# Attention inside a four-layer kernel: twelve split key tiles instead of eight, row sums by adding transfers

## The chip, the cores and the metric

The kernel runs on one core of a Trainium2 chip, as one program. The metric is the device time of one execution in microseconds (us), by the median of several executions. TensorE (PE) multiplies matrices into PSUM, with PEld for its weight loads; VectorE (DVE), ScalarE (ACT) and GpSimd (POOL) work on tiles; SyncE (SP) issues transfers; GpSimd can issue transfers too. Each engine works through its own queue in order and waits on semaphores where the program says so.

## The reference

Two layers of two parts each, on 2048 tokens of width 256 in fp32: a recurrent token mixer, a feed-forward part with low-rank experts, an attention with 16 heads of 128, and a feed-forward part with routed experts. Only the attention is touched:

```python
q = x @ (wq_codes * scales) + bq          # k and v in the same way; x is layer-normed
scores = einsum('bqhd,bkhd->bhqk', q, k) / sqrt(128)
attn = softmax(scores, axis=-1)
out = einsum('bhqk,bkhd->bqhd', attn, v).reshape(B, S, 16 * 128)
x = x + out @ (wo_codes * scales) + bo
```

## The kernel before

The attention (from line 1482) works through U = 64 query blocks: 16 heads by 4 blocks of 512 queries. The 2048 keys are 16 key tiles of 128, in 4 chunks of 4 tiles. A step is one chunk of one block, 256 steps and a few more; `divmod(s, 4)` gives the block u and the chunk c of a step, and a chunk that is scored in step s is shifted and exponentiated in step s + 5 (SUB) and multiplied with v in step s + 6 (PV). Scores lie with keys on partitions and queries along the row.

What each engine does in a step, in its own order:

- TensorE: `score` (12 products, three per key tile, into the four banks of psum_s); at c = 0 `turn_top`, four transposes of the block's maxima; at c = 1 the q projection of the next block (`project`, 12 products); in every fourth block a k projection for the next head; `weigh`, the value product of an earlier chunk into psum_o; at c = 0 `spread_top` (line 1760), which waits for VectorE's row maxima; output projections (`project_out`), half 0 at c = 3 and half 1 at c = 0; in some steps v projections of the next two heads. Projections, outputs and turned maxima share the two banks of psum_w in turn: a job waits (`claim`) until VectorE has taken the job two before it.
- ScalarE: `keep` (line 1847) copies half a chunk of scores, two key tiles, from PSUM to the probability tile; `exp` (1853) for the earlier chunk; `split_hi` (1861), the rounded high part of the split tiles; and the high parts of q, k, v and of the output.
- VectorE: `shift` (1929) subtracts the row maxima from two halves; `largest` (1940) takes the running maximum from PSUM, and frees the score bank; `row_max` (1948); low parts of q and k (1921) and of the output (1971); `sum_groups` and `invert_sums` for the sums of the softmax; `add` (1983) adds an output half to the tokens.
- GpSimd: `split_lo` (2079), the low part of the split tiles, and `add_up` (2103 to 2117), which adds up the exponentials of a chunk half by half and folds them at the block's end.
- SyncE: loads of weights, and `move_sums`, which takes the block's sums through HBM so that they come back one token per partition.

In `weigh` a key tile is either *split* (probabilities and v each as a high and a low float32r part, three products, by the helper `three`, lines 881 to 883) or *plain* (an fp32 product, line 1772, which the trace shows as two passes). `PAIRED = (2, 2, 2, 2)` makes two tiles of each chunk split, eight of 16. The probabilities lie in two buffers of 16 tiles, one for each of two blocks; a keep into a buffer waits until the value product and the sums of the block two before are done with the chunk. At the end of the stage VectorE adds up the last block's exponentials itself (`last_sums`, 2001), while GpSimd splits weights of the next part (`split_shared`, 2081).

## Time and profile before

| | |
|---|---|
| median of 3 runs | 2695.83 us (2695.45 to 2697.96) |
| profiled execution, its own time | 2695.6 us |
| its span | 2693.8 us, granted clock 0.988 |
| busy in the span | PE 95%, PEld 69%, DVE 80%, ACT 62%, POOL 81% |
| attention's keeps | 493.9 to 2419.1 us |

The page gives shares of the whole span; the attention's keeps stretch over 1925 us of it. An engine's busy time for TensorE comes with modelled ends, so lengths of products overlap; what a product costs is read from one start to the next. "Idle before" is the time for which an engine stood still just ahead of an instruction, with what ended it.

### The profile page before, as it was taken

To read this page: it belongs to the slowest core of one execution; us is meant where nothing else is said; L and a number is where in the kernel's file an instruction comes from. 1 tells how busy PE (TensorE), PEld (TensorE's weight loads), DVE (VectorE), ACT (ScalarE), POOL (GpSimd) and SP (SyncE) were. 2 spreads that over 40 slices of the span, in tenths; PEclk is the share of its full clock that TensorE was granted. 3 is DMA by queue.
4 is the path that set the end of the run, shared out by engine and by line. 5 is a ranking of instruction groups with operands and counts; after the bars stand their busy time and mean duration, and the time that the engine had idled before them with its cause. 6 is when DMAs were issued, how large, how long until landed. Compare 5 with 4: busy or idle time off the path is not lost. (4 is left out here: it accounts for less than half of the span.)

```text
span 2693.8 us, 32626 instructions
## 1 busy us (share of the span) xinstructions
PE 2562.2 (95%) x10837; PEld 1849.5 (69%) x10837; DVE 2153.8 (80%) x3080; ACT 1669.6 (62%) x1914; POOL 2180.4 (81%) x1109
## 2 busy tenths in 40 slices
PE   7986999799999999999999999999999999996998
PEld 2333776677777777777777777776777777764877
DVE  5767676588888888888888888888888888887365
ACT  2234232477767777776777677767767777775165
POOL 2543899299989998998899899889989998997466
PEclk9998999999999999999999999999999999998999
DMA  2002565100000000000000000000000000003721
GB/s 72 0 0 67 162 175 172 34 13 5 9 19 3 13 5 17 5 10 5 17 13 1 21 5 9 5 17 5 9 21 1 13 5 9 1 5 68 250 71 56
DMA packets 122488, 93.73 MB, mean 35 GB/s; under 512 B 55423, under 2 KB 110962, under 8 KB 122067
## 3 DMA queue, kind: packets, MB, share of 16 engines
q1 hardware_dynamic: 119346, 84.43, 11.1%
q0 software_dynamic: 2976, 7.22, 0.8%
q8 instruction: 89, 1.46, 0.2%
q14 instruction: 77, 0.62, 0.1%
HBM read 64.95 MB, written 27.56 MB: 34 GB/s over the span
## 5 line engine op out<-in xcount | busy, mean ns | idle before, releaser
L1940 DVE TENSOR_TENSOR at_top<-at_psum_s,at_top 128x512 f32<-128x512 f32 x960 | 662.0, 690 | 190.1 <-ACT at_prob L1847 166.9
L1847 ACT ACTIVATE at_prob<-at_psum_s 128x1024 f32<-128x1024 f32 x512 | 521.4, 1018 | 347.4 <-PE at_psum_s L883 347.4
L2079 POOL TENSOR_TENSOR at_p_lo<-at_prob,at_p_hi 128x1024 fp32r<-128x1024 f32 x256 | 616.3, 2408 | 4.7 <-PE at_psum_o L883 3.5
L1853 ACT ACTIVATE at_prob<-at_prob 128x1024 f32<-128x1024 f32 x512 | 538.5, 1052 | 109.0 <-DVE at_prob L1929 107.7
L1929 DVE TENSOR_TENSOR at_prob<-at_prob,at_psum_m 128x1024 f32<-128x1024 f32 x512 | 604.0, 1211 | 0.0
L2108 POOL TENSOR_TENSOR at_acc<-at_acc,at_prob 128x1024 f32<-128x1024 f32 x189 | 453.3, 2398 | 82.7 <-ACT at_prob L1853 71.1
L1772 PE MATMUL at_psum_o<-at_prob,at_v 128*128 128x512 f32 x1024 | 483.1, 594 | 7.6 <-issue 3.7
L2112 POOL TENSOR_TENSOR at_acc<-at_acc,at_prob 128x1024 f32<-128x1024 f32 x189 | 454.8, 2406 | 0.0
L881 PE MATMUL at_psum_s<-at_q_hi,sw_gate_up_hi 128*128 128x512 f32 x1024 | 402.6, 393 | 5.4 <-DVE sw_gate_up_lo L1921 5.4
L882 PE MATMUL at_psum_s<-at_q_lo,sw_gate_up_hi 128*128 128x512 f32 x1024 | 401.5, 392 | 0.0
L883 PE MATMUL at_psum_s<-at_q_hi,sw_gate_up_lo 128*128 128x512 f32 x1024 | 400.3, 391 | 0.0
L881 PE MATMUL at_psum_o<-at_p_hi,at_v_hi 128*128 128x512 f32 x512 | 294.1, 574 | 2.3 <-POOL at_p_lo L2079 2.1
L1772 PEld LDWEIGHTS at_psum_o<-at_prob,at_v 128*128 128x128 f32 x1024 | 188.6, 189 | 151.6 <-issue 124.2
L1861 ACT ACTIVATE at_p_hi<-at_prob 128x1024 fp32r<-128x1024 f32 x256 | 271.3, 1060 | 8.3
L2103 POOL TENSOR_TENSOR at_acc<-at_prob 128x1024 f32<-128x1024 f32 x63 | 151.4, 2403 | 122.8 <-ACT at_prob L1853 122.6
L881 PEld LDWEIGHTS at_psum_s<-at_q_hi,sw_gate_up_hi 128*128 128x128 f32 x1024 | 193.1, 189 | 43.1 <-DVE sw_gate_up_lo L1921 6.4
L883 PEld LDWEIGHTS at_psum_s<-at_q_hi,sw_gate_up_lo 128*128 128x128 f32 x1024 | 192.9, 188 | 42.9
L882 PEld LDWEIGHTS at_psum_s<-at_q_lo,sw_gate_up_hi 128*128 128x128 f32 x1024 | 193.1, 189 | 35.7
L883 PE MATMUL at_psum_o<-at_p_hi,at_v_lo 128*128 128x512 f32 x512 | 202.2, 395 | 0.0
L882 PE MATMUL at_psum_o<-at_p_lo,at_v_hi 128*128 128x512 f32 x512 | 199.7, 390 | 0.0
L881 PEld LDWEIGHTS at_psum_o<-at_p_hi,at_v_hi 128*128 128x128 f32 x512 | 96.6, 189 | 87.5 <-issue 51.5
L882 PEld LDWEIGHTS at_psum_o<-at_p_lo,at_v_hi 128*128 128x128 f32 x512 | 96.9, 189 | 62.7 <-issue 51.5
(348 smaller groups left out, 4602.9 us busy)
## 6 DMA issues: line engine op xcount, KB each, us to landing
ef_gate_up<-in_ef_gate_up SPq DMA_DIRECT2D x8, 1024.0 KB, 13.3
at_wq_split<-lf_pieces SPq DMA_DIRECT2D x8, 512.0 KB, 2.9
at_wk_split<-lf_pieces SPq DMA_DIRECT2D x8, 512.0 KB, 3.4
at_wv_split<-lf_pieces SPq DMA_DIRECT2D x8, 512.0 KB, 3.0
at_wo_split<-lf_pieces SPq DMA_DIRECT2D x8, 512.0 KB, 3.7
at_sum_rows<-at_group_sums SPq DMA_DIRECT2D x256, 2.0 KB, 1.5
ef_down<-in_ef_down SPq DMA_DIRECT2D x8, 512.0 KB, 12.6
ef_rows_in<-ef_zeros SPq DMA_DIRECT2D x23, 128.5 KB, 6.8
```

The lines of the kernel that those rows point to most:

```text
L881: nc.tensor.matmul(out, a_hi, b_hi, start=start, stop=False, **kw)
L882: nc.tensor.matmul(out, a_hi, b_lo, start=False, stop=False, **kw)
L883: return nc.tensor.matmul(out, a_lo, b_hi, start=False, stop=stop, **kw)
L1772: nc.tensor.matmul(psum_o[:], v[:, plain_at[kt], half], prob[u % 2][:, kt, :], start=(c == 0 and t == PAIRED[c]), stop=False)
L1847: nc.scalar.activation(pair(u, c, half), psum_s[:, 2 * half:2 * half + 2, :], ACT.Copy).then_inc(kept, 1)
L1853: nc.scalar.activation(part, part, ACT.Exp, scale=SCALE).then_inc(exp_done, 1)
L1861: nc.scalar.activation(p_hi[:, at:at + PAIRED[c], :], prob[u % 2][:, c * KPC:c * KPC + PAIRED[c], :], ACT.Copy).then_inc(p_hi_ready, 1)
L1929: nc.vector.tensor_tensor(part, part, psum_m[:].unsqueeze(1).to_broadcast([P, 2, BT]), ALU.subtract).then_inc(shifted, 1)
L1940: nc.vector.tensor_tensor(top[:, u % 2, :], psum_s[:, t, :], top[:, u % 2, :], ALU.max).then_inc(maxed, 1)
L2079: nc.gpsimd.tensor_tensor(p_lo[:, at, :], part, p_hi[:, at, :].bitcast(F32), ALU.subtract).then_inc(p_lo_ready, 1)
L2108: nc.gpsimd.tensor_tensor(acc2[:], acc2[:], pair(u, c, 0), ALU.add).then_inc(summed, 1)
L2112: nc.gpsimd.tensor_tensor(acc2[:], acc2[:], pair(u, c, 1), ALU.add).then_inc(summed, 1)
```

## The change

1. Split tiles: `PAIRED = 3`, three of each chunk's four tiles, twelve of 16. v has its high and low parts for twelve tiles. The rounded and the low parts of the probabilities lie in a ring of five tiles, written in pieces of one or two tiles (`pieces`), and TensorE frees them tile by tile.
2. The probabilities lie in a ring of seven chunks (28 tiles instead of 32).
3. Row sums: GpSimd no longer adds. SyncE copies the first chunk's halves into `sums` (`begin_sums`), GpSimd issues transfers that add the later halves there (`add_half`), and folds four tiles to one at the start of the next block (`fold`). A keep waits for the transfer that reads the chunk seven before it. A new wait of `add_half` is for the landing of the same half's transfer before.
4. The last block's sums are turned by TensorE (`turn_last_sums`) instead of going through HBM, and VectorE's `last_sums` is spread over three steps.
5. Orders: the q projection goes from c = 1 to c = 2, between scores and value product; both output halves go to c = 1; `sum_groups` goes to c = 3, ahead of the maxima; inversion and both additions go to c = 1. Some loads of weights move by a step or two.

The core of the diff:

```diff
-    STEPS = U * CH + 9
-
-    PAIRED = (2, 2, 2, 2)
-
-    PAIR_AT = (0, max(PAIRED[0::2]))
-    PAIR_ROOM = PAIR_AT[1] + max(PAIRED[1::2])
-    split_at = {kt: n for n, kt in enumerate(kt for kt in range(KT) if kt % KPC < PAIRED[kt // KPC])}
+    LAST_OUT = (U + 1) * CH + 3
+    STEPS = LAST_OUT + 2
+
+    CHUNK_RING, PAIRED, PAIR_RING = 7, 3, 5
+
+    def pieces(n):
+
+        at = PAIRED * n % PAIR_RING
+        return ((0, 2), (2, 1)) if at + 2 <= PAIR_RING else ((0, 1), (1, 1), (2, 1))
+
+    def pair_slots(n, t, count):
+        at = (PAIRED * n + t) % PAIR_RING
+        return slice(at, at + count)
+
+    split_at = {kt: n for n, kt in enumerate(kt for kt in range(KT) if kt % KPC < PAIRED)}
...
+    def outputs(u, c):
+
+        if u == U + 1 and c < 2:
+            return (c,)
+        return (0, 1) if c == 1 and 3 <= u <= U else ()
...
-        if c == 1 and u + 1 < U:
+        if c == 2 and u + 1 < U:
             job(("q", *divmod(u + 1, NB)))
         if s < 3:
             job(("k", 0, s + 1))
         if u % NB == NB - 1 and u < U - 1:
             job(("k", u // NB + 1, c))
-        if c == 3 and 2 <= u < U + 2:
-            job(("out", u - 2, 0))
-        if c == 0 and 3 <= u < U + 3:
-            job(("out", u - 3, 1))
+        for half in outputs(u, c):
+            job(("out", u - 3, half))
+        if (u, c) == (U + 1, 2):
+            job(("sum", U - 1))
+        if s >= LAST_OUT:
+            job(("out", U - 1, s - LAST_OUT))
...
-            p_hi, p_lo = (sb(f"at_p_{part}", [P, PAIR_ROOM, BT], F32R) for part in ("hi", "lo"))
-            prob = [sb(f"at_prob{j}", [P, KT, BT]) for j in range(2)]
+            p_hi, p_lo = (sb(f"at_p_{part}", [P, PAIR_RING, BT], F32R) for part in ("hi", "lo"))
+            prob = sb("at_prob", [P, CHUNK_RING, KPC, BT])
             top = sb("at_top", [P, 2, BT])
             row_top = sb("at_row_top", [P, KPC])
-            acc2 = sb("at_acc2", [P, 2, BT])
+            ones = top[:, 0, 0:P]
+            sums = sb("at_sums", [P, KPC, BT])
             acc = sb("at_acc", [P, BT])
+            bo = acc[:, 0:D]
...
-            halves = {key: n for n, key in enumerate(k for k in jobs if k[0] in "qk")}
-            first_rows = prob[1][:, 0:2, :].rearrange("p a n -> p (a n)").rearrange("p (j d) -> p j d", j=TPB)
+            halves = {key: n for n, key in enumerate(k for k in jobs if k[0] in "qk" or k[0] == "v" and k[2] in paired_jobs)}
...
+            def wait_sums(eng, u, c, half):
+                if c == 0:
+                    eng.wait_ge(sums_begun[half], 16 * (u + 1))
+                else:
+                    eng.wait_ge(sums_added[half], 16 * (u * (CH - 1) + c))
...
+                    def begin_sums(u):
+                        for half in range(2):
+                            sp.wait_ge(exp_done, 2 * u * CH + half + 1)
+                            if u >= 1:
+                                sp.wait_ge(folded, 2 * u - 1 + half)
+                            sp.dma_start(sums_half(half), pair(u, 0, half)).then_inc(sums_begun[half], 16)
+
                     def move_sums(u):
                         sp.wait_ge(row_sums, 4 * u + 2)
-                        if u >= 1:
-                            sp.wait_ge(token_sums_loaded, 16 * u)
                         to = sum_rows.rearrange("(a i) (g t) -> i a g t", a=4, g=4)
                         for g in range(4):
                             sp.dma_start(to[:, :, g, :], group_sums[bass.ts(g, 32), :].rearrange("i (a t) -> i a t", a=4)
-                                         ).then_inc(group_sums_stored, 16)
-                        sp.wait_ge(group_sums_stored, 64 * (u + 1))
+                                         ).then_inc(sums_moved, 16)
+                        sp.wait_ge(sums_moved, 80 * u + 64)
...
-                        if t == 9 and 1 <= h < NH:
+                        if t == 10 and 1 <= h < NH:
                             sp.wait_ge(w_ready, jobs["out", h * NB - 1, 1] + 1)
                             load_o(sp, h)
-                        if t == 10 and h + 1 < NH:
+                        if t == 12 and h + 1 < NH:
                             sp.wait_ge(w_ready, jobs["q", h, NB - 1] + 1)
                             load_qk(sp, 0, h + 1)
                         if (t == 7 and h == 0 or t == 9 and h % 2 == 0 and h >= 2) and h // 2 + 1 < NH // 2:
                             sp.wait_ge(w_ready, jobs["v", h // 2, KT // 2 - 1] + 1)
                             load_v(sp, h // 2 + 1)
+                        u, c = divmod(s - SUB, CH)
+                        if c == 0 and 0 <= u < U - 1:
+                            begin_sums(u)
                         u, c = divmod(s, CH)
-                        if c == 2 and 2 <= u < U + 2:
+                        if c == 3 and 2 <= u < U + 1:
...
-                        for t in range(PAIRED[c], KPC):
-                            pe.wait_ge(exp_done, 2 * (u * CH + c) + t // 2 + 1)
+                        n = u * CH + c
+                        for t in range(PAIRED, KPC):
+                            pe.wait_ge(exp_done, 2 * n + t // 2 + 1)
                             kt = c * KPC + t
-                            nc.tensor.matmul(psum_o[:], v[:, plain_at[kt], half], prob[u % 2][:, kt, :],
-                                             start=(c == 0 and t == PAIRED[c]), stop=False)
-                        pe.wait_ge(p_lo_ready, u * CH + c + 1)
-                        at = PAIR_AT[c % 2]
-                        for t in range(PAIRED[c]):
-                            kt = c * KPC + t
+                            nc.tensor.matmul(psum_o[:], v[:, plain_at[kt], half], prob[:, n % CHUNK_RING, t, :],
+                                             start=(c == 0 and t == PAIRED), stop=False)
+                        for t in range(PAIRED):
+                            pe.wait_ge(p_lo_ready, PAIRED * n + t + 1)
+                            kt, at = c * KPC + t, (PAIRED * n + t) % PAIR_RING
                             last = three(nc, psum_o[:], v_hi[:, split_at[kt], half], v_lo[:, split_at[kt], half],
-                                         p_hi[:, at + t, :], p_lo[:, at + t, :],
-                                         start=False, stop=(c == CH - 1 and t == PAIRED[c] - 1))
-                        last.then_inc(pv_done, 1)
+                                         p_hi[:, at, :], p_lo[:, at, :],
+                                         start=False, stop=(c == CH - 1 and t == PAIRED - 1))
+                            last.then_inc(pairs_weighed, 1)
...
-                        if c == 1 and u + 1 < U:
+                        if c == 2 and u + 1 < U:
                             project(0, *divmod(u + 1, NB))
                         if s < 3:
                             project(1, 0, s + 1)
                         if u % NB == NB - 1 and u < U - 1:
                             project(1, u // NB + 1, c)
-                        if c == 3 and u == U:
-                            project_out(u - 2, 0)
-                        if c == 0 and u == U + 1:
-                            project_out(u - 3, 1)
+                        if u == U + 1:
+                            for half in outputs(u, c):
+                                project_out(u - 3, half)
                         if 0 <= pu < U:
                             weigh(pu, pc)
                         if c == 0 and 1 <= u <= U:
                             spread_top(u - 1)
-                        if c == 3 and 2 <= u < U + 2 and u != U:
-                            project_out(u - 2, 0)
-                        if c == 0 and 3 <= u < U + 3 and u != U + 1:
-                            project_out(u - 3, 1)
+                        if u <= U:
+                            for half in outputs(u, c):
+                                project_out(u - 3, half)
+                        if (u, c) == (U + 1, 2):
+                            turn_last_sums()
+                        if s >= LAST_OUT:
+                            project_out(U - 1, s - LAST_OUT)
...
-                        if u >= 2 and half == 0:
-                            act.wait_ge(pv_done, (u - 2) * CH + c + 1)
-                            act.wait_ge(summed, ((u - 2) * CH + c + 1) * 2)
+                        old = u * CH + c - CHUNK_RING
+                        if old >= 0:
+                            if half == 0:
+                                act.wait_ge(pairs_weighed, PAIRED * (old + 1))
+                            wait_sums(act, *divmod(old, CH), half)
...
+                    def split_hi(u, c, t, count):
+                        n, m = u * CH + c, PAIRED * (u * CH + c) + t + count - 1
+                        act.wait_ge(exp_done, 2 * n + (t + count - 1) // 2 + 1)
+                        if m >= PAIR_RING:
+                            act.wait_ge(*pair_free(m - PAIR_RING))
+                        nc.scalar.activation(p_hi[:, pair_slots(n, t, count), :], prob[:, n % CHUNK_RING, t:t + count, :],
+                                             ACT.Copy).then_inc(p_hi_ready, count)
...
-                        if c == 2 and 2 <= u < U + 2:
-                            sum_groups(u - 2)
-                        if c == 3 and 2 <= u < U + 2:
-                            invert_sums(u - 2)
-                            add(u - 2, 0)
-                        if c == 0 and 3 <= u < U + 3:
+                        if c == 1 and 3 <= u < U + 2:
+                            invert_sums(u - 3)
+                            add(u - 3, 0)
                             add(u - 3, 1)
+                        if (u, c) == (U + 1, 2):
+                            invert_last_sums()
+                        if s >= LAST_OUT:
+                            add(U - 1, s - LAST_OUT)
...
+                    def split_lo(u, c, t, count):
+                        n, m = u * CH + c, PAIRED * (u * CH + c) + t + count - 1
+                        pool.wait_ge(p_hi_ready, m + 1)
+                        if m >= PAIR_RING:
+                            pool.wait_ge(*pair_free(m - PAIR_RING))
+                        at = pair_slots(n, t, count)
+                        nc.gpsimd.tensor_tensor(p_lo[:, at, :], prob[:, n % CHUNK_RING, t:t + count, :],
+                                                p_hi[:, at, :].bitcast(F32), ALU.subtract).then_inc(p_lo_ready, count)
...
+                    def add_half(u, c, half):
+                        pool.wait_ge(exp_done, 2 * (u * CH + c) + half + 1)
+                        wait_sums(pool, u, c - 1, half)
+                        pool.dma_start(sums_half(half), pair(u, c, half), accum_op=ALU.add
+                                       ).then_inc(sums_added[half], 16)
+
+                    def fold(u):
+                        for half in range(2):
+                            wait_sums(pool, u, CH - 1, half)
+                        nc.gpsimd.tensor_tensor(sums_half(1), sums_half(0), sums_half(1), ALU.add).then_inc(folded, 1)
+                        pool.wait_ge(folded, 2 * u + 1)
+                        if u >= 1:
+                            pool.wait_ge(row_sums, 4 * (u - 1) + 1)
+                        nc.gpsimd.tensor_tensor(acc[:], sums[:, 2, :], sums[:, 3, :], ALU.add).then_inc(folded, 1)
...
-                        if 0 <= eu < U - 1:
-                            add_up(eu, ec)
+                        if 0 <= eu < U:
+                            for half in range(2):
+                                if ec >= 1 and eu < U - 1 and half == 1:
+                                    add_half(eu, ec, 0)
+                                for t, count in pieces(s - SUB):
+                                    if (t >= 2) == half:
+                                        split_lo(eu, ec, t, count)
+                        if ec == 0 and 1 <= eu < U:
+                            fold(eu - 1)
+                        if ec >= 1 and 0 <= eu < U - 1:
+                            add_half(eu, ec, 1)
```

`pairs_weighed` counts split tiles, and `hi_ready` now also counts v's high parts. `invert_last_sums` is a reduction and a reciprocal on the turned sums.

## Rows read from the trace of the kernel before

**Rows 1.** The page's first part: each engine's busy us, share and instructions.

```profile
PE 2562.2 (95%) x10837; PEld 1849.5 (69%) x10837; DVE 2153.8 (80%) x3080; ACT 1669.6 (62%) x1914; POOL 2180.4 (81%) x1109
```

**Rows 2.** The keeps' line by source: durations (ns), first and last start (us).

```profile
L1847 ACT ACTIVATE at_prob<-at_psum_s x512: 1002/1027/1035, 493.9 to 2419.1; 128x1024 f32<-128x1024 f32 x171
```

**Rows 3.** Waits between 500 and 2410 us: total, times, longest.

```profile
DVE at_top L1940 <- ACT at_prob L1847: 165.4, 191, 2.8
...
PE at_psum_m L1760 <- DVE at_row_top L1948: 16.4, 18, 1.5
```

**Rows 4.** Groups by line and shape on GpSimd: busy us, mean ns, idle before.

```profile
L2079 POOL TENSOR_TENSOR at_p_lo<-at_prob,at_p_hi 128x1024 fp32r<-128x1024 f32 x256 | 616.3, 2408 | 4.7 <-PE at_psum_o L883 3.5 <-ACT at_p_hi L1861 1.1
...
L2117 POOL TENSOR_TENSOR at_acc<-at_acc 128x512 f32<-128x512 f32 x63 | 81.1, 1287 | 4.9
```

**Rows 5.** Order of time on TensorE, one block: start, length (us), line, tiles.

```profile
1374.41 0.40 PE L881 MATMUL at_psum_s<-at_q_hi,sw_gate_up_hi 128*128 128x512 f32 x1
...
1401.29 0.65 PE L1760 MATMUL at_psum_m<-ident,at_row_top 128*128 128x128 f32 x4 [0.76 <-DVE at_row_top L1948]
...
1402.49 0.40 PE L881 MATMUL at_psum_s<-at_q_hi,sw_gate_up_hi 128*128 128x512 f32 x1
...
1405.26 0.40 PE L881 MATMUL at_psum_w<-x_hi,at_w_hi 128*128 128x512 f32 x1
...
1406.65 1.88 PE L1772 MATMUL at_psum_o<-at_prob,at_v 128*128 128x512 f32 x4
...
1408.60 0.39 PE L882 MATMUL at_psum_o<-at_p_lo,at_v_hi 128*128 128x512 f32 x1
...
1409.75 0.39 PE L881 MATMUL at_psum_s<-at_q_hi,sw_gate_up_hi 128*128 128x512 f32 x1
```

**Rows 6.** Order of time on VectorE, then ScalarE, in the same block.

```profile
1400.56 0.68 DVE L1948 TENSOR_REDUCE at_row_top<-at_psum_w 128x4 f32<-128x512 f32 x1
...
1402.69 0.88 DVE L1983 SCALAR_TENSOR_TENSOR x_tok<-at_psum_w,at_rsum,x_tok 128x256 f32<-128x256 f32 x2
...
1408.18 1.42 DVE L1940 TENSOR_TENSOR at_top<-at_psum_s,at_top 128x512 f32<-128x512 f32 x2 [1.02 <-ACT at_prob L1847]
1409.70 0.75 DVE L1921 SCALAR_TENSOR_TENSOR at_q_lo<-at_psum_w,at_cols,at_q_hi 128x512 fp32r<-128x512 f32 x1
1410.37 1.21 DVE L1929 TENSOR_TENSOR at_prob<-at_prob,at_psum_m 128x1024 f32<-128x1024 f32 x1
...
1405.09 1.05 ACT L1853 ACTIVATE at_prob<-at_prob 128x1024 f32<-128x1024 f32 x1
...
1407.14 1.00 ACT L1847 ACTIVATE at_prob<-at_psum_s 128x1024 f32<-128x1024 f32 x1
...
1408.99 0.68 ACT L1838 ACTIVATE at_q_hi<-at_psum_w,at_cols 128x512 fp32r<-128x512 f32 x1
```

**Rows 7.** DMA issues: count, KB each, median us from issue to landing.

```profile
at_wq_split<-lf_pieces SPq DMA_DIRECT2D x8, 512.0 KB, 2.9
...
at_w_hi<-at_wq_split SPq DMA_DIRECT2D x16, 128.0 KB, 2.3
...
at_prob<-in_ef_shared_gate_up SPq DMA_DIRECT2D x1, 1024.0 KB, 5.5
...
ef_before<-ef_tokens,ef_row_ids POOLq DMA_INDIRECT x23, 2.9
```

**Rows 8.** Order of time on GpSimd in the last stage: its own DMA issues.

```profile
2601.80 2.92 POOL L2704 DMA_INDIRECT out_dram<-ef_result,ef_row_ids  x1 [0.91 <-DVE ef_row_ids L2651]
2605.03 1.04 POOL L2696 DMA_INDIRECT ef_before<-ef_tokens,ef_row_ids  x1 [0.31 <-issue]
```

**Rows 9.** Order of time at the stage's end: VectorE, then GpSimd.

```profile
2448.53 12.17 DVE L2012 TENSOR_TENSOR at_top<-at_top,at_prob 128x1024 f32<-128x1024 f32 x6
...
2468.67 1.66 DVE L1983 SCALAR_TENSOR_TENSOR x_tok<-at_psum_w,at_rsum,x_tok 128x256 f32<-128x256 f32 x4
...
2463.48 1.28 POOL L2094 TENSOR_TENSOR sw_gate_up_lo<-at_prob,sw_gate_up_hi 128x512 fp32r<-128x512 f32 x1
```

167 lines of the change are left out of this document (78 added, 89 removed).

## The prediction

> **What bounds the kernel now.** I read the shares of the whole run first, then the span of the attention stage, then the waits inside it, and last the order of time through one query block. The shares [rows 1] show TensorE busy 95% of the span and GpSimd and VectorE at 80%: one engine is nearly full, two are close behind. The keeps of line 1847 run from 493.9 to 2419.1 us, 512 of them in 64 query blocks [rows 2]: 1925.2 / 511 x 8 = 30.1 us a block, 71% of the span, so only this stage matters. In its waits [rows 3] TensorE loses little: 16.4 us in 18 waits for the row maxima before the spread of line 1760. VectorE waits 165 us for ScalarE's keeps.
>
> The order of time [rows 5] shows a block with no k or v projection. It takes 1402.49 - 1374.41 = 28.08 us. TensorE's work in it is 4 score groups of 2.77 (1402.49 to 1405.26), 4 value products of 3.10 (1406.65 to 1409.75), a q projection of 1.39, a spread with an output half behind it 1.20 (1401.29 to 1402.49), and the other half and the turn, about as much again: 27.3 us. The rest is about one wait at the spread. So TensorE bounds these blocks only just; the other candidate is a chain through two engines [rows 6]: shift 1.21 (DVE), exponential and high part 2.05 (1405.09 to 1407.14), keep of the second half 1.04 (ACT), two maxima 1.4 (DVE): 5.7 us a step, 22.8 a block. Behind the maxima stand an output addition 0.8 (0.88 with its end), the low part of q 0.67, the turned sums 1.36 (two operations estimated at the 0.68 of the row maximum) and two small operations with the other addition 1.2: 26.8 us, and some 1.3 us of waits for score halves make the 28.08. GpSimd is no freer: 4 low parts of 2.41, 7 additions of the same shape and a fold of 1.29 [rows 4] are 27.8 us.
>
> Blocks come in groups of eight (two heads). By the code two of eight carry k projections (5.6 us more on TensorE), three carry the eight v projections, three are bare.
>
> **The change part by part.** *A third split tile.* From 1406.65 to 1408.60 TensorE issues the four passes of two plain tiles and one split product, 1.95 us; from there to 1409.75 five split products, 1.15, so 0.23 each [rows 5]. A plain tile costs (1.95 - 0.23)/2 = 0.86, a split one 3 x 0.23 = 0.69. One tile of each chunk changes: 0.17 x 256 = **43.5 us** less on TensorE, 0.68 a block. ScalarE gets 512 more columns of high part a chunk, 0.6 to 0.68 (q's high part is one such copy [rows 6]), behind the second exponential; it has the room, but what is queued behind it comes later: q's and k's high parts, and so VectorE's low parts. In one chunk of five the ring of five slots cuts the pieces into three, about 0.1 more. The ring adds a wait: the third tile's high and low parts need the first split tile of the value product in the same step, done about 4.5 us after its scores begin (5.9 behind a projection); ScalarE comes to it at 6.6, so nothing.
>
> *Row sums.* GpSimd loses seven additions a block (16.9 us), and gets four low parts of one tile (1.29, the price of the 128x512 fold), one wide fold (2.4) and six accumulating transfers to issue. An issue from GpSimd is bounded by 1.04 and 2.92 us, plus 0.31 [rows 8]; I take 1.04, since the gather, like these transfers, has 128 rows, and the 2.92 of the scatter appears beside other VectorE work than the attention has. GpSimd then needs 14.8 + 3.7 + 6 x 1.35 = 26.6 us a block, as full as before. The transfers land in L us from issue. Nothing in the trace adds in a transfer. Lower end: 512 KB in 2.9 us, and GpSimd's 128 KB takes 0.6 longer than SP's 128 KB (2.9 against 2.3), so 3.5. Upper end: an addition that costs like a move of twice the bytes, 5.5 + 0.6 = 6.1 [rows 7]. I take 5.
>
> Placing a bare block queue by queue: GpSimd issues the addition of a half about 6.5 us after that of the chunk before, because it waits for ScalarE's high part between; the fold follows the last issue by about 5.2 us; a chunk's slot in the ring of seven is wanted 7 us after its addition is issued; the copy that begins the next sums lands about 0.6 us before the keep that needs its chunk, and that keep can be 1 us late before an exponential is. So L of 5 costs nothing, and **L of about 6.5 is the point from which every us counts**. SP's new wait (for the exponential and the fold) has only the sums' own moves behind it and the weight loads, which lead their use by a step or more: nothing.
>
> *Orders.* VectorE's tail behind the maxima in a bare block becomes: second step 0.4 + two additions 1.58; third step q's low part 0.67 after a wait of 0.65 for the longer ScalarE queue; fourth step about 0.5, as the turned sums now stand before the maxima, in VectorE's idle (1.02 before the maxima [rows 6]). 22.8 + 1.98 + 1.32 + 0.5 = 26.6, and 0 to 1.3 of waits for score halves: 26.6 to 27.9. Stepping through the block with the waits where they fall I get 27.4. That is 0.68 less than 28.08, just what TensorE saves: the three bare blocks keep their gain, but through VectorE and ScalarE, with a full us of TensorE idle. The q projection in the third step gives VectorE's low part of the output 1.39 us more before TensorE wants it.
>
> *New waits on TensorE.* Both output halves now stand in the second step, and the two banks of psum_w go round. In a k block the second half claims the bank of that step's k projection, which VectorE frees only after k's low part: second keep at 4.65 us after the scores begin, then 2.56 as q's now [rows 6] plus 0.65 and 0.7, about 8.6, where TensorE comes at 2.77 + 1.39 + 2.93 + 0.75 = 7.8. About 0.9 us, behind it the next step's scores; 15 blocks, 13.5 us. In the v block whose second step has two v projections, the first claims the bank of the first output half; its addition ends at 8.4 us, TensorE comes at 7.1: 1.3 us, 7 times, 9 us. Both are bounded by nothing (VectorE early) and by twice that. Together **22 us given back** (0 to 45).
>
> *End of the stage.* Now VectorE adds up the last block in 12.17 us after the last shifts, then waits for a round trip, and ends at 2470.33; GpSimd's last split ends at 2464.76 [rows 9]. After the change the sums are spread over the steps and turned on TensorE, so GpSimd's end decides: 5 us less (0 to 9).
>
> **Sum.** 43.5 - 22 + 5 = 26.5 from 2695.6 (the profiled execution; span 2693.8 and 1.8 around it; the median of the three is 2695.83): **2669 us**. With the unknown costs at their ends: 43.5 + 9 gives 2643, and 43.5 - 45 - 0 with the bare blocks at 27.9 (24 x 0.5 = 12) gives 2709. Its own range is 2643 to 2692, as all the bad ends together are unlikely.
>
> **Rivals.** *The transfers set the pace.* If L exceeds 6.5, the round of fold, copy and three additions is longer than the block: three L follow each other, so each us more costs 3 us in 62 blocks, less in the long ones, say 150 us. At L = 7 the time is 2669 + 75 = 2744, at 8 about 2890: slower. For it: the upper end of L is near the point, and GpSimd waits in order, so a late addition also holds the low parts behind it. Against it: nothing else moves data in this stage. The Trainium skill (Collectives: The Full Stack, "The bandwidth ceiling: the fold count and why AG ≠ RS ≠ AR") says that an adding transfer reads two sources and therefore runs at half the rate of a copy. By that rule L would be at the upper end, 6.1, the sum would stay at 2669 without a margin, and this rival would gain; no row of this trace adds in a transfer.
>
> *GpSimd becomes the bound.* With issues of 2.92 + 0.31 it needs 37.9 us a block against 30.1: 62 x 7.8 = 480 us, 3150. Against it: no such VectorE work stands beside them.
>
> *Nothing comes of it.* If the two-engine chain of bare blocks stays at 28 and the claims cost double, 43.5 - 16 - 45 + 5 leaves 2708, and half of that gives 2689 to 2701: no change. What speaks for it is that three queues are within 1.5 us of each other.
>
> **How the numbers follow.** A difference below 0.2% (5.4 us) can't be told from none. Forecast (faster) 0.63; no change 0.11; slower 0.26, of which 0.19 transfers, 0.04 GpSimd's issues, 0.03 the claims at their worst. The range runs from 2640 to 2745: some 0.04 is left out below, 0.15 above.
>
> **What would show it.** Right: value products of 2.93 us from start to start; bare blocks of about 27.4; waits of TensorE for the additions of line 1983 and k's low part at the claims, under 25 us together; additions by transfer landing in 4 to 6 us; the stage ended by GpSimd. Wrong: keeps on ScalarE or issues on GpSimd that wait for a transfer (the round sets the pace), an issue over 2 us, or value products that wait for low parts.

## The result, and the profile after

The changed kernel takes 2699.08 us (median of 20 runs, 2695.07 to 2702.9), the kernel before 2695.68 beside it: a ratio of 1.0015, 95% interval 1.0009 to 1.0021. The interval lies above 1 and, but for its upper end, inside the 0.2% below which the prediction counts no change; the forecast was 2669, faster. The profiled execution took 2695.07 us, the lowest of the 20, so the trace shows some 4 us less than the median; its span is 2693.3.

The page's first part shows that work did move. The columns are those of [rows 1].

```profile
PE 2541.2 (94%) x11097; PEld 1894.0 (70%) x11097; DVE 2145.2 (80%) x3110; ACT 1852.6 (69%) x2253; POOL 1940.9 (72%) x1416
```

TensorE is busy 21 us less, with modelled ends. ScalarE has 183 us more, GpSimd 240 less. So TensorE's saved time must have turned into waiting. (`sw_gate_up_hi` and `sw_gate_up_lo` are the high and low part of k here: the keys lie in tiles that later hold those weights.) The waits of the same stretch as [rows 3], after the change:

```profile
DVE at_top L1990 <- ACT at_prob L1895: 81.3, 105, 2.8
DVE at_q_lo L1969 <- ACT at_q_hi L1884: 58.0, 62, 1.5
...
PE at_psum_s L881 <- DVE at_top L1990: 26.3, 35, 0.9
...
PE at_psum_w L881 <- DVE sw_gate_up_lo L1969: 11.6, 15, 1.0
...
PE at_psum_w L881 <- DVE x_tok L2041: 9.6, 7, 1.4
...
PE at_psum_m L1796 <- DVE at_row_top L1998: 1.4, 1, 1.4
```

The wait at the spread (16.4 us in [rows 3]) has all but gone. Three waits of TensorE stand in its place: 26.3 us in which scores wait for VectorE's maxima, and 21.2 us (11.6 and 9.6) at the claims on psum_w, 15 for k's bank and 7 for an output's. And VectorE now waits 62 times, 58 us, for the high part of q.

One plain block (the 30th), in order of time on TensorE, as in [rows 5]: start, length, line, tiles.

```profile
1360.72 0.47 PE L881 MATMUL at_psum_s<-at_q_hi,sw_gate_up_hi 128*128 128x512 f32 x1 [0.79 <-DVE at_top L1990]
...
1374.69 0.40 PE L881 MATMUL at_psum_s<-at_q_hi,sw_gate_up_hi 128*128 128x512 f32 x1
...
1378.82 1.02 PE L1809 MATMUL at_psum_o<-at_prob,at_v 128*128 128x512 f32 x2
1381.76 0.39 PE L881 MATMUL at_psum_s<-at_q_hi,sw_gate_up_hi 128*128 128x512 f32 x1
...
1384.49 1.02 PE L1809 MATMUL at_psum_o<-at_prob,at_v 128*128 128x512 f32 x2
1388.39 0.47 PE L881 MATMUL at_psum_s<-at_q_hi,sw_gate_up_hi 128*128 128x512 f32 x1 [0.79 <-DVE at_top L1990]
```

In the third step the value product runs from 1378.82 to 1381.76: 2.94 us, 0.16 less than the 3.10 before. In the fourth it starts at 1384.49, and the next scores come 3.90 later, 0.96 late. The block lasts 27.67 us. What made the maxima late stands in the same block, on VectorE and then on ScalarE:

```profile
1381.11 1.42 DVE L1990 TENSOR_TENSOR at_top<-at_psum_s,at_top 128x512 f32<-128x512 f32 x2 [0.17 <-ACT at_prob L1895]
1383.30 0.75 DVE L1969 SCALAR_TENSOR_TENSOR at_q_lo<-at_psum_w,at_cols,at_q_hi 128x512 fp32r<-128x512 f32 x1 [0.77 <-ACT at_q_hi L1884]
1383.97 2.34 DVE L1977 TENSOR_TENSOR at_prob<-at_prob,at_psum_m 128x1024 f32<-128x1024 f32 x2
1386.23 0.70 DVE L2004 STREAM_TRANSPOSE at_top<-at_acc 128x512 f32<-128x512 f32 x1
1386.96 0.69 DVE L2008 TENSOR_REDUCE at_group_sums<-at_top 128x16 f32<-128x512 f32 x1
1387.57 2.93 DVE L1990 TENSOR_TENSOR at_top<-at_psum_s,at_top 128x512 f32<-128x512 f32 x4
...
1380.98 1.04 ACT L1901 ACTIVATE at_prob<-at_prob 128x1024 f32<-128x1024 f32 x1
1382.06 0.63 ACT L1908 ACTIVATE at_p_hi<-at_prob 128x512 fp32r<-128x512 f32 x1
1382.60 0.67 ACT L1884 ACTIVATE at_q_hi<-at_psum_w,at_cols 128x512 fp32r<-128x512 f32 x1
```

Read it backwards. The scores at 1388.39 want the first maximum of the step, which starts at 1387.57. VectorE has worked without a gap since 1383.30. There it stood for 0.77 us, for q's high part, and ScalarE came to that only after the third tile's new high part (0.63 us at 1382.06), although TensorE had gone on from q's products to the value product at 1378.82.

From one block's first scores to the next's, in us, medians over blocks 8 to 59, by the place in a group of eight. The last two columns are experiments told below:

| place | before | changed | q and k early | and values apart |
|---|---|---|---|---|
| 0 | 29.93 | 29.28 | 29.28 | 29.29 |
| 1 (two values in one step) | 34.95 | 35.20 | 35.18 | 33.72 |
| 2 | 28.49 | 28.82 | 27.95 | 27.95 |
| 3, 7 (k projections) | 32.62 | 33.25 | 32.38 | 32.39 |
| 4 | 27.06 | 27.36 | 26.45 | 26.46 |
| 5, 6 | 28.07 | 27.65 | 26.78 | 26.79 |

The transfers do what they should. First GpSimd's group of adding issues, then two rows of the list of DMA issues (KB each, median us from issue to landing):

```profile
L2166 POOL DMA_DIRECT2D at_sums<-at_prob x378 | 372.9, 987 | 13.7 <-DMA at_sums<-at_prob 6.9 <-issue 3.4 <-ACT at_p_hi L1908 1.9
```

```profile
at_sums<-at_prob POOLq DMA_DIRECT2D x378, 512.0 KB, 5.3
at_sums<-at_prob SPq DMA_DIRECT2D x126, 512.0 KB, 2.9
```

And the stage's end, GpSimd's last split and then VectorE, where [rows 9] had 2463.48 and 2468.67:

```profile
2466.86 1.26 POOL L2160 TENSOR_TENSOR sw_gate_up_lo<-at_prob,sw_gate_up_hi 128x512 fp32r<-128x512 f32 x1
```

```profile
2465.35 1.62 DVE L2041 SCALAR_TENSOR_TENSOR x_tok<-at_psum_w,at_rsum,x_tok 128x256 f32<-128x256 f32 x4
2471.47 1.41 DVE L85 BATCH_NORM_STATS2 bn_stats<-x_tok 128x6 f32<-128x256 f32 x4 [4.50 <-PEq L1686]
```

VectorE's last addition ends 3.4 us earlier than before, but GpSimd's last split 3.4 later, at 2468.12, and the next stage starts only 3.3 us behind that. The same statistics began at 2470.65 before. The last scores started at 2410.29, against 2413.00: 2.7 us gained up to there, 3.5 lost behind. And of the 2.7, 1.9 lie ahead of the attention, whose first scores start at 489.09 against 490.96: from first to last scores it takes 1921.2 us against 1922.0.

### The profile page after: what moved, and what is told of

The parts are those of the page before. It is cut to its first block and busy times, and to the rows that moved or that the text cites. A ratio compares the mean times of both kernels' runs of the same rounds, so it can differ in the third digit from the quotient of the medians.

```text
span 2693.3 us, 34964 instructions
## 1 busy us (share of the span) xinstructions
PE 2541.2 (94%) x11097; PEld 1894.0 (70%) x11097; DVE 2145.2 (80%) x3110; ACT 1852.6 (69%) x2253; POOL 1940.9 (72%) x1416
## 5 line engine op out<-in xcount | busy, mean ns | idle before, releaser
L2144 POOL TENSOR_TENSOR at_p_lo<-at_prob,at_p_hi 128x512 fp32r<-128x512 f32 (+1 forms) x563 | 1012.4, 1803 | 418.2 <-issue 178.0
L1908 ACT ACTIVATE at_p_hi<-at_prob 128x512 fp32r<-128x512 f32 (+1 forms) x563 | 438.2, 787 | 41.2 <-PE at_psum_o L883 14.9
L881 PE MATMUL at_psum_s<-at_q_hi,sw_gate_up_hi 128*128 128x512 f32 x1024 | 411.1, 401 | 31.2 <-DVE at_top L1990 26.3
L881 PE MATMUL at_psum_o<-at_p_hi,at_v_hi 128*128 128x512 f32 x768 | 408.1, 531 | 6.4 <-POOL at_p_lo L2144 6.4
L2166 POOL DMA_DIRECT2D at_sums<-at_prob x378 | 372.9, 987 | 13.7 <-DMA at_sums<-at_prob 6.9
L883 PE MATMUL at_psum_o<-at_p_hi,at_v_lo 128*128 128x512 f32 x768 | 305.2, 397 | 0.0
L882 PE MATMUL at_psum_o<-at_p_lo,at_v_hi 128*128 128x512 f32 x768 | 303.3, 395 | 0.0
L1809 PE MATMUL at_psum_o<-at_prob,at_v 128*128 128x512 f32 x512 | 264.9, 599 | 5.9 <-DVE at_oT_lo L2029 4.7
L881 PEld LDWEIGHTS at_psum_o<-at_p_hi,at_v_hi 128*128 128x128 f32 x768 | 145.8, 190 | 94.2 <-issue 53.0
L883 PEld LDWEIGHTS at_psum_o<-at_p_hi,at_v_lo 128*128 128x128 f32 x768 | 145.3, 189 | 34.1
L2172 POOL TENSOR_TENSOR at_sums<-at_sums 128x1024 f32<-128x1024 f32 x63 | 151.5, 2404 | 20.2 <-DMA at_sums<-at_prob 19.9
```

Source lines behind the costliest of these rows:

```text
L881: nc.tensor.matmul(out, a_hi, b_hi, start=start, stop=False, **kw)
L882: nc.tensor.matmul(out, a_hi, b_lo, start=False, stop=False, **kw)
L883: return nc.tensor.matmul(out, a_lo, b_hi, start=False, stop=stop, **kw)
L1809: nc.tensor.matmul(psum_o[:], v[:, plain_at[kt], half], prob[:, n % CHUNK_RING, t, :], start=(c == 0 and t == PAIRED), stop=False)
L1908: nc.scalar.activation(p_hi[:, pair_slots(n, t, count), :], prob[:, n % CHUNK_RING, t:t + count, :], ACT.Copy).then_inc(p_hi_ready, count)
L2144: nc.gpsimd.tensor_tensor(p_lo[:, at, :], prob[:, n % CHUNK_RING, t:t + count, :], p_hi[:, at, :].bitcast(F32), ALU.subtract).then_inc(p_l ...
```

## The experiments

Three theories went in. *Order*: TensorE did get its 43.5 us, and the order of the jobs took them back. *Transfers*: the adding transfers and GpSimd's waits set the pace. *Extra work*: the third tile's work on ScalarE and GpSimd eats what it saves. After the first four runs the first and the last were joined into a sharper one, *ScalarE's order*: the third high part stands ahead of the high parts of q and k, and VectorE and TensorE are late by it. All runs, against the kernel before on the same chip (its median moved between 2693.7 and 2694.8). e3 leaves out most of the row sums, so that the last stage routes other tokens, and its whole time can't be set beside the others:

| run | median us | ratio to before, 95% interval |
|---|---|---|
| e1 orders before | 3010.41 | 1.1167 (1.1143 to 1.1191) |
| e2 two tiles | 2682.57 | 0.9949 (0.9936 to 0.9963) |
| e3 tiny transfers | 2690.47 | 0.9979 (0.9970 to 0.9989) |
| e4 sums behind | 2748.05 | 1.0198 (1.0180 to 1.0215) |
| e5 short high part | 2682.09 | 0.9954 (0.9941 to 0.9968) |
| e6 short low part | 2697.71 | 1.0016 (1.0006 to 1.0025) |
| e7 q early | 2670.22 | 0.9914 (0.9901 to 0.9928) |
| e8 q and k early | 2656.18 | 0.9858 (0.9843 to 0.9873) |
| e9 two tiles, q and k early | 2679.01 | 0.9944 (0.9931 to 0.9958) |
| e10 before, q and k early | 2706.72 | 1.0042 (1.0029 to 1.0056) |
| e11 q in the second step | 2724.62 | 1.0111 (1.0095 to 1.0126) |
| e12 values apart | 2646.47 | 0.9820 (0.9807 to 0.9834) |

**e1, the old order of jobs.**

```diff
+    def outs(u, c):
+
+        return [(u - 2, 0)] if c == 3 and 2 <= u <= U else [(u - 3, 1)] if c == 0 and 3 <= u <= U + 1 else []
...
-        for half in outputs(u, c):
-            job(("out", u - 3, half))
+        for o, half in outs(u, c):
+            job(("out", o, half))
...
-                        if c == 3 and 2 <= u < U + 1:
+                        if c == 2 and 2 <= u < U + 1:
                             move_sums(u - 2)
...
-                        if c == 2 and u + 1 < U:
+                        if c == 1 and u + 1 < U:
                             project(0, *divmod(u + 1, NB))
...
+                        if c == 2 and 2 <= u < U + 1:
+                            sum_groups(u - 2)
+                        if c == 3 and 2 <= u < U + 1:
+                            invert_sums(u - 2)
+                            add(u - 2, 0)
...
```

> The changed kernel (third split tile, ring of seven chunks, row sums by transfers, turn of the last sums at the end all kept) with the order of jobs of the kernel before: first output half and its addition in the fourth step, second in the first, row sums grouped in the third step behind the maxima, query projection in the second step. Theory of the order (TensorE did get its 43.5 us, and the new order of the jobs took them back through waits on the banks of psum_w and on late maxima): 2660 to 2680 us, about 27 us of claims on psum_w and some 10 of the 30 us of waits for the maxima gone. Theory of the transfers (the adding transfers and GpSimd's waits for them hold the steps back) and theory of the extra work (the third tile's work on ScalarE and GpSimd eats what TensorE saves): no less than 2692 us.

Measured: 3010 us, far slower than any theory had it. The view of waits of this run, 500 to 2760 us, and one block on VectorE and on SP:

```profile
DVE at_rsum L2019 <- DMA at_token_sums<-at_sum_rows: 225.2, 62, 6.1
...
PE at_psum_m L1800 <- DVE at_row_top L2003: 153.8, 40, 6.8
```

```profile
1502.40 0.69 DVE L2013 TENSOR_REDUCE at_group_sums<-at_top 128x16 f32<-128x512 f32 x1
...
1514.10 0.18 DVE L2019 TENSOR_REDUCE at_rsum<-at_token_sums 128x4 f32<-128x16 f32 x1 [5.29 <-DMA at_token_sums<-at_sum_rows]
...
1503.11 2.92 SPq L1710 DMA_DIRECT2D at_sum_rows<-at_group_sums  x4
1510.11 0.34 SPq L1715 DMA_DIRECT2D at_token_sums<-at_sum_rows  x1
```

The row sums leave VectorE at 1503.1 and are wanted back in the fourth step, but come at 1514.1; VectorE stands in its own order meanwhile, and everything with it. In the kernel before, with the same order, this wait cost 2.7 us between 500 and 2410 us. So the changed kernel's two steps between grouping and inversion, in place of one, give the row sums the time that their way takes beside the adding transfers; the claims are their price. My theory, that the new order only took time, fell.

Not all of e1's loss is waiting. The granted clock falls too: in TensorE's wait of 6.23 us that ends at 1519.71 it goes down, and from 1518 to 1522 us it is 0.50 of full speed, the lower of the two levels (1.2 GHz). Over the attention it is 0.95, against 1.00 in the changed kernel, and TensorE is busy 1945.2 us instead of 1855.6 for as many products (8535 and 8523): some 90 of the 309 us by which this stretch is longer.

**e2, two tiles instead of three.**

```diff
-    CHUNK_RING, PAIRED, PAIR_RING = 7, 3, 5
+    CHUNK_RING, PAIRED, PAIR_RING = 7, 2, 4
...
     def pieces(n):
...
-        at = PAIRED * n % PAIR_RING
-        return ((0, 2), (2, 1)) if at + 2 <= PAIR_RING else ((0, 1), (1, 1), (2, 1))
+        return ((0, 2),)
```

> The changed kernel with two split tiles in each chunk instead of three (a ring of four slots for the pieces), everything else as changed: order, transfers, ring. Theory of the order: TensorE's 43.5 us come back as work, but stand in part in the place of waits for late maxima (32 blocks by at most 0.68 us, 22 us), so 15 to 35 us slower than the changed kernel, 2714 to 2734 us. Theory of the extra work: ScalarE and GpSimd are relieved by as much, so within 8 us of the changed kernel. Theory of the transfers: they are unchanged, so the time is set by them and stays within 8 us.

Measured: 2682.6, 16.5 us faster than with three. All theories had slower or equal; the sign says that the third tile, as it stood, cost more than its 43.5 us. The rest of the change is by itself worth 0.5% against the kernel before.

**e3, tiny transfers.**

```diff
-                        nc.vector.reciprocal(rsum[:, u % 2, :], rsum[:, u % 2, :]).then_inc(row_sums, 1)
+                        nc.vector.memset(rsum[:, u % 2, :], 0.01).then_inc(row_sums, 1)
...
-                        pool.dma_start(sums_half(half), pair(u, c, half), accum_op=ALU.add
+                        pool.dma_start(sums[:, 2 * half:2 * half + 2, 0:64], pair(u, c, half)[:, :, 0:64], accum_op=ALU.add
```

> The changed kernel, in which each adding transfer moves an eighth of its columns (64 of 512 of each tile), and the reciprocal of the row sums is a constant: left out is most of the row sum, so the attention's outputs are scaled wrongly and the last stage routes other tokens; only the attention stage (start of the last scores at 2410.3 us in the changed kernel) is to be read. Theory of the transfers: the last scores start 15 us earlier or more. Theories of the order and of the extra work: within 4 us of 2410.

Measured: the last scores start at 2408.92 instead of 2410.29, a gain of 1.4 us. But the first scores start 3.6 us later in this run (492.67 against 489.09), so from first to last scores it is 5.0 us shorter. That is a little more than the 4 us that the other theories allow, and a third of the 15 that the theory of the transfers wanted: the transfers cost something, but don't set the pace.

**e4, the grouping behind the maxima.**

```diff
-                        if c == 3 and 2 <= u < U + 1:
-                            sum_groups(u - 2)
                         if u < U:
                             largest(u, c, 0)
...
                             largest(u, c, 1)
+                        if c == 3 and 2 <= u < U + 1:
+                            sum_groups(u - 2)
```

> The changed kernel with the grouping of the row sums (1.4 us of VectorE in the fourth step) moved from ahead of the step's maxima to behind them. Theory of the order: the maxima of the fourth step end about 1.4 us earlier, and the 0.9 us that the next scores wait for them in half of the blocks shrink: 7 to 20 us faster than the changed kernel. Theories of the transfers and of the extra work: no change over 4 us.

Measured: 49 us slower than the changed kernel. Its waits, 500 to 2410 us:

```profile
PE at_psum_w L881 <- DVE sw_gate_up_lo L1969: 28.0, 15, 2.2
PE at_psum_m L1796 <- DVE at_row_top L1998: 23.4, 38, 1.4
...
PE at_psum_s L881 <- DVE at_top L1990: 2.6, 8, 0.6
```

The maxima do come in time, 26.3 us down to 2.6, but the spread (23.4 us instead of 1.4) and k's claim (28.0 instead of 11.6) pay more. Behind the maxima the grouping stands ahead of the next shifts, and ScalarE's waits for shifts grow from 68.6 to 121.6 us. So its place ahead of the maxima was no cause, only a place where lateness showed.

These waits add 15 us, not 49. Much of the rest is clock, in the blocks with k projections. After TensorE's wait of 1.82 us for k's bank, which ends at 1091.71, the granted clock is 0.50 (1.2 GHz) from 1094 to 1096 us, and the third step of such blocks takes 10.04 to 10.07 us in the median instead of 8.48: some 24 us over the 15 blocks. In the changed kernel the wait for that bank at 1317.00 (1.02 us) is followed by a clock of 1.00.

**e5 and e6, the third tile's high part short on ScalarE, its low part short on GpSimd.**

```diff
+                        part = slice(0, 32 if t == 2 and u >= 4 else BT)
-                        nc.scalar.activation(p_hi[:, pair_slots(n, t, count), :], prob[:, n % CHUNK_RING, t:t + count, :],
+                        nc.scalar.activation(p_hi[:, pair_slots(n, t, count), part],
+                                             prob[:, n % CHUNK_RING, t:t + count, part],
...
```

In e6 `split_lo` on GpSimd gets the same `part`.

> The changed kernel, in which from the fifth block on ScalarE's high part of the third split tile covers 32 of its 512 columns (0.64 us per step shrink to about 0.2), with TensorE, GpSimd, VectorE and all transfers as they are; the other columns keep a stale high part, which GpSimd's low part makes up for but for its rounding. Theory of ScalarE (its 0.64 us more in each step make the high parts of q and k late, VectorE's low parts behind them late, and so the maxima of the fourth step and the releases of psum_w): 25 to 50 us faster than the changed kernel, 2649 to 2674 us, the fourth step of a plain block 5.7 to 5.9 us instead of 6.6 and the second step of a block with a key projection 8.5 to 9.0 instead of 9.63. Theory of GpSimd (its 1.6 us more in each step) and theory of the transfers: within 6 us of 2699.

> The changed kernel, in which from the fifth block on GpSimd's low part of the third split tile covers 32 of its 512 columns (1.6 us per step shrink to some 0.3); the rest of that low part is stale, so the value product is off by the rounding of the high part and by old low parts. Theory of ScalarE: within 6 us of the changed kernel's 2699 but for some 3 us at the stage's end, where GpSimd splits the last weights. Theory of GpSimd: 15 us faster or more.

Measured: 2682.1 with the high part short, 17 us faster; 2697.7 with the low part short, within 1.4 us of the changed kernel. So it is ScalarE, not GpSimd. The high part shrank from 630 to 230 ns (groups by line and shape, e5), and the fourth step of a plain block from 6.60 to 6.20, the second step of the k block at place 7 from 9.63 to 9.23: **each by the same 0.40 us**. I had put the fourth step at 5.7 to 5.9 and the gain at 25 us or more; the short piece left 34.7 of VectorE's 58.0 us of waiting for q:

```profile
L1909 ACT ACTIVATE at_p_hi<-at_prob 128x32 fp32r<-128x32 f32 x240 | 55.2, 230 | 22.3 <-PE at_psum_o L883 15.2
```

```profile
DVE at_q_lo L1971 <- ACT at_q_hi L1884: 34.7, 62, 1.5
PE at_psum_s L881 <- DVE at_top L1992: 14.2, 35, 0.8
```

**e7 and e8, the high part of q, then of k too, ahead on ScalarE.** No work is left out; each goes from the end of its step to behind the second keep.

```diff
                             if u < U:
                                 keep(u, c, half)
+                            if half == 1 and c == 2 and u + 1 < U:
+                                project_hi(0, *divmod(u + 1, NB))
+                            if half == 1 and u % NB == NB - 1 and u < U - 1:
+                                project_hi(1, u // NB + 1, c)
...
-                        if c == 2 and u + 1 < U:
-                            project_hi(0, *divmod(u + 1, NB))
...
-                        if u % NB == NB - 1 and u < U - 1:
-                            project_hi(1, u // NB + 1, c)
```

This is the edit of e8; e7 moves q's part alone.

> The changed kernel with the high part of q, on ScalarE, moved from the end of the third step to behind the step's second keep, ahead of the second half's exponential and of the third tile's high part. Theory of ScalarE: VectorE's 0.77 us of waiting for it go, in half of the blocks (32 by 0.6 to 0.93 us) the next scores don't wait for the maxima: 15 to 30 us faster, 2669 to 2684 us. If the third tile's work hurts by the exponentials that it delays and not by q, or if VectorE is full anyway: within 6 us of 2699.

> As the run with q early, and the high part of k moved in the same way, in all four steps of the blocks that project keys. Theory of ScalarE: the 15 waits of 1 us of an output half for the bank that k holds go too, 8 to 15 us faster than with q alone, 2655 to 2675 us. If the exponentials are then late (they wait for the projection on TensorE, which ends 4 to 5.5 us into the step), slower than with q alone by some us.

Measured: 2670.2 and 2656.2, so 29 us for q and 14 more for k. Waits of TensorE, 500 to 2410 us, with q early and then with both:

```profile
PE at_psum_w L881 <- DVE sw_gate_up_lo L1969: 11.5, 15, 1.0
...
PE at_psum_s L881 <- DVE at_top L1990: 1.0, 2, 0.6
```

```profile
PE at_psum_w L881 <- DVE x_tok L2041: 9.6, 7, 1.4
...
PE at_psum_s L881 <- DVE at_top L1990: 1.0, 2, 0.6
...
PE at_psum_w L881 <- DVE sw_gate_up_lo L1969: 0.2, 1, 0.2
```

The wait for the maxima falls from 26.3 to 1.0 with q, k's claim from 11.5 to 0.2 with k, and the time follows each. Both ranges held.

**e9 and e10, the same places with two tiles, and in the kernel before.** The edit is that of e8, in e9 on the kernel of e2; in e10 the projection of q stands in the second step.

> Two split tiles in each chunk, and the high parts of q and k early on ScalarE, the rest as in the changed kernel. Theory of ScalarE's order: with two tiles ScalarE had room, so the order changes little there (some 5 us of waits for k's bank): 2673 to 2683 us; the difference to the run with three tiles and q and k early (2656) is what the third tile is worth once the order lets it through, 17 to 27 us of its 43.5. If the early places are a gain by themselves that has nothing to do with the third tile: as much as with three tiles, 43 us, 2640 us.

> The kernel before, with the high parts of q and k moved on ScalarE to behind the second keep of their step, nothing else. Theory of ScalarE's order: its trace shows no wait of VectorE for the high part of q (there ScalarE has no third piece), so within 4 us of the kernel before, 2690 to 2698. If the early places help any version: 20 us faster or more.

Measured: 2679.0 with two tiles, 3.6 us from e2; 2706.7 in the kernel before, 12 us slower than it. The early places are little gain of their own: they let the third tile through, which is then worth 2679.0 - 2656.2 = 22.8 us. The other half of its 43.5 us stays open: in the blocks at places 3, 5, 6 and 7 e8 is only 0.23 to 0.30 us shorter than e9, and no run here separates why. In the kernel before I expected nothing within 4 us, and missed: the exponential behind the early high part comes later there, and with it GpSimd's low parts. The third step of a plain block rises from 5.83 to 6.36 us, and TensorE waits for low parts 39 times (waits of e10); that the exponential is the link is argued from the order, not tested apart:

```profile
PE at_psum_o L881 <- POOL at_p_lo L2079: 10.7, 39, 0.9
```

**e11, q back in the second step.**

```diff
-                        if c == 2 and u + 1 < U:
+                        if c == 1 and u + 1 < U:
                             project(0, *divmod(u + 1, NB))
...
```

> The changed kernel with the query projection back in the second step on TensorE, ScalarE and VectorE (and its load as before), everything else as changed, both output halves included. Theory of ScalarE's order: the low part of q then waits for its high part in the step that also holds both additions on VectorE, so VectorE carries more lateness into the third and fourth step; no gain, 2695 to 2720 us. If the new place of q is what cost the change its gain: 2660 to 2680 us.

Measured: 2724.6, 26 us slower than the changed kernel, a little above the range. TensorE waits 61 times for q's low part at an output half's claim (waits up to 2438 us), and the second step of a plain block takes 9.63 us:

```profile
PE at_psum_w L881 <- DVE at_q_lo L1969: 51.9, 61, 4.3
```

The new place of q is needed, as long as both output halves stand in the second step.

**e12, the value projections out of the second step**, on e8.

```diff
-    V_JOBS = ((0,), (1,), (2,), (3, 4), (5,), (6,), (7,))
+    V_JOBS = ((0,), (1,), (2, 3), (), (4, 5), (6,), (7,))
```

> As the run with q and k early, and of the value projections none in the second step any more, where two of them and two output halves follow one another in one block of eight (11.6 us, 1.6 of them a wait for VectorE's addition, 7 times 11 us in all): they go in pairs to the first and the third step. If that wait is a matter of the order alone: 6 to 12 us faster than with q and k early, 2644 to 2650 us. If VectorE's copies of the pairs are late in their new steps: no gain, 2653 to 2660 us.

Measured: 2646.5, 9.7 us faster than e8; the block of that step goes from 35.18 to 33.72, and the 9.6 us of waits for x_tok at the claim are gone from the view. This version beats both kernels, by 1.8% and 1.9%.

## Why the prediction was wrong

**Right.** The value product: 2.93 forecast, 2.94 measured. The landing: 5 against 5.3, under the 6.5 from which it would count, and the issue 1.04 against a mean of 0.99, so both rivals that rest on transfers and GpSimd fell (e3, e6). That a landing of 5 "costs nothing" holds only nearly: with 3.2 (e3) the attention was 5.0 us shorter. The Trainium skill (Collectives: The Full Stack, "The bandwidth ceiling: the fold count and why AG ≠ RS ≠ AR") has the adding step of a ring, which reads two sources, at half the rate of the copying one; the trace agrees about, with 5.3 us from GpSimd against 2.9 for SP's copy of the same bytes, though both times hold the issue and the issuers differ. The claims: 22 us forecast in 15 and 7 waits, 21.2 listed in 15 and 7. The plain blocks' own length: 27.4 forecast, 27.36 and 27.65 measured.

**The step that failed** is "the three bare blocks keep their gain". I worked out one block, of 28.08 us with a wait at the spread in it, and let its 0.68 stand for all. But the wait had only 18 cases in [rows 3], where three bare blocks in each of eight groups would have 24. The block at place 4 took 27.06 before, with no such wait, as this one (the 29th) does on TensorE:

```profile
1338.92 0.40 PE L881 MATMUL at_psum_s<-at_q_hi,sw_gate_up_hi 128*128 128x512 f32 x1
...
1365.99 0.40 PE L881 MATMUL at_psum_s<-at_q_hi,sw_gate_up_hi 128*128 128x512 f32 x1
```

The same goes for the one at place 2 (28.49, a value projection included). TensorE alone bounded them: with the same products in the new order (e2) they take 27.06 and 28.50. VectorE and ScalarE's chain of 27.4 was a gain against 28.08 and a loss against 27.06. These two places rose by 0.30 and 0.33 instead of falling by 0.68: 1.0 x 16 blocks = 16 us. At places 5 and 6 the gain was 0.42, not 0.68: 4 us. The blocks with k projections rose by 0.63, not by the 0.22 that 0.9 for the claim less 0.68 gives: 0.41 x 15 = 6.2 us; the one at place 1 by 0.25 and not 0.62, 3 us back.

**The end of the stage** failed as well: "5 us less" was 3.5 more. I had GpSimd's end right as what decides, but not that it would come later. From the last scores to the end of GpSimd's last split it takes 57.8 us, against 51.8 before. With two split tiles (e2) it takes 55.3, so the third low parts make 2.5 of these 6.0 us; where the other 3.5 come from stays open. With this the missed terms are 16 + 4 + 6.2 - 3 + 8.5 = 32 us. By the medians of the runs 30 are missing, in the profiled pair 26; the terms come from medians over blocks, so the sum closes only to some 6 us.

Of its cause I had every piece: "what is queued behind it comes later: q's and k's high parts, and so VectorE's low parts" and a wait of 0.65 us for q (measured 0.77). What I didn't do is follow that wait to TensorE in a block where TensorE had no wait to give up. The runs e5, e7 and e8 show it there: 0.40 us off ScalarE's piece takes 0.40 off the step, and two reordered copies give back 43 us.

Of the third rival, nothing comes of it, the result was right (2689 to 2701), but by luck: neither of its conditions came, as the plain blocks' chain took 27.36 to 27.65 us and not 28, and the claims cost what was forecast and not double. Still open is how much of e1's 310 us belongs to the later row sums alone, since it changed three places at once and the clock fell with it.

## What to carry to other kernels

When work goes from the bounding engine to one that "has the room", look at what is queued behind the new piece on that engine, and follow it to the bounding engine in each kind of block, above all in those where that engine doesn't wait today. A wait that a change removes is a gain only in the blocks that have it. Then reorder before giving up: a small producer that others wait for belongs ahead of bulk work with slack. Measure it in each version, as the same order that gave 43 us here cost 12 in the kernel before (e10).

## What the runs showed of the hardware

Small moves are slowed by the bulk transfers beside them. The 128 KB of q's weights landed in 2.3 us before [rows 7]. Here is the row sums' read in the kernel before, then the weights and that read in the changed one, and then with the tiny transfers of e3, from the lists of DMA issues:

```profile
at_token_sums<-at_sum_rows SPq DMA_DIRECT2D x64, 8.0 KB, 1.6
```

```profile
at_w_hi<-at_wq_split SPq DMA_DIRECT2D x16, 128.0 KB, 5.3
at_token_sums<-at_sum_rows SPq DMA_DIRECT2D x63, 8.0 KB, 3.5
```

```profile
at_w_hi<-at_wq_split SPq DMA_DIRECT2D x16, 128.0 KB, 2.4
at_token_sums<-at_sum_rows SPq DMA_DIRECT2D x63, 8.0 KB, 1.7
```

An eighth of the added bytes, and both are back about where they were: 5.3 to 2.4 us and 3.5 to 1.7. Not every move follows: the 128 KB of k's weights went from 2.3 to 3.2 and stay at 3.2 in e3, where SP's plain copies of 512 KB are as before. I had put the price of the adding transfers on GpSimd alone, and written that "nothing else moves data in this stage". It lies in the way of the row sums too. In e1 their 2 KB stores took 4.3 us in the median, against 1.5 in the kernel before and 1.9 in the changed one, and their read 3.2; that this is the adding transfers' doing there too is argued from e3, as e1 was not run with short ones.

The second thing is TensorE's clock, as e1 and e4 show it: at 0.50 of full speed (1.2 GHz) from 1094 to 1096 us behind a wait of 1.82 us in e4, and from 1518 to 1522 in and behind one of 6.23 in e1. There a late producer cost more than the wait that the list names.
